# Where the shared expert stands among q, k and V, in a fused attention and expert layer

## The chip, the cores and the metric

The kernel runs on one core of a Trainium2 chip. The metric is the device time of one execution in microseconds (us). It is written engine by engine: TensorE (PE in the rows, its weight loads PEld), VectorE (DVE), ScalarE (ACT), GpSimd (POOL) and SyncE (SP). Each engine works through its own queue in order, and the engines wait for each other by semaphores. DMAs are issued from SyncE's queue and from GpSimd's.

## The reference, cut to what matters

There are 2 x 2048 = 4096 tokens of 256 numbers. A layer norm is followed by two branches that are added to the input: attention with 16 heads of 64, and a mixture of 32 experts (8 chosen per token, at most 512 tokens per expert) with one shared expert beside it.

```
xn = layernorm(x)
Q, K, V = xn @ W_Q + b_Q, xn @ W_K + b_K, xn @ W_V + b_V        # 16 heads x 64
attn    = softmax(Q K^T / 8) V @ W_O + b_O
idx, w  = top8(sigmoid(xn @ router) + bias)                     # experts and weights of each token
buf[slot(token, expert)] = xn[token]                            # slot < 512, else dropped
ye      = (silu(min(g, 7)) * clip(u, -7, 7)) @ down,  g, u = buf @ gate_up
routed  = sum over the token's 8 experts of w * ye[slot]
shared  = (silu(xn @ shared_gate) * (xn @ shared_up)) @ shared_down
out     = x + attn + routed + shared
```

## The kernel before

The program has three stages, one after the other, each a block that all engines enter and leave together: `project_and_route`, `run_experts`, `attend`. The change is in the first alone.

The first stage holds all 4096 tokens in SBUF, as 32 tiles of 128 (`NT`) or 8 chunks of 512 (`NC`). It normalizes them, turns them (`xnT`), and computes the router's scores; VectorE works out the routing. Then TensorE does three kinds of work on `xnT`:

- **q and k** (`qk`), 16 units per chunk, 128 in all. A unit is a pair of heads times 512 tokens. ScalarE takes it from PSUM rounded (`part_hi`), a second engine makes the rest (`part_lo`): GpSimd for chunks 0 to 2 (`ROUTED`), VectorE for chunks 3 to 7. SyncE stores both (`store_qk`). Units go through PSUM banks 4 to 7 and four buffers.
- **the shared expert** (`shared`), 8 chunks. A chunk has four `gate_up` units (banks 0 to 3), which ScalarE and VectorE make into `hid`, and one down projection (banks 4 and 5). VectorE adds the input to it and writes the sum into `base`. There is one `base` buffer, for one chunk; SyncE stores it, and VectorE waits for that store before it writes the next chunk:

```
                wait_pos(dve, base_stored, c * 16)
```

- **V**, 64 units (a tile of 128 tokens times half the heads), through banks 0 to 3. VectorE adds the bias into `v_rows`, which are the four `part_hi` buffers, and SyncE stores them.

Beside this GpSimd scatters the tokens to their experts' rows in `xbuf`, in device memory: for each of the 32 tiles it copies the indices and the tile to a staging buffer (two of them, in turn), then issues 8 indirect DMAs. It reuses a staging buffer when the 8 DMAs that read it have landed. SyncE later waits for all 256 of them (`scattered`) and loads the rows and weights of the first two experts (`load_expert`, three DMAs each), so that the second stage finds them. That wait and these loads stand in SyncE's queue among V's stores, ahead of tile 24 (`EXPERTS_AT`).

The order is written out by hand in each engine's program. On TensorE it is: q and k of chunks 0 to 2, the shared expert, q and k of chunks 3 to 7, V. The other engines' programs follow it. The stage ends when SyncE has seen every store land.

Of the kernel before, what the change touches and what calls it, by code (L numbers as in the profile page):

```python
# [16 lines left out]
NT = TOK // P  # L17
DK = D // P
H, DH = 16, 64
E, K = 32, 8  # L20
# [4 lines left out]
NC = TOK // CH  # L25
TPC = CH // P
# [10 lines left out]
def wait_apart(eng, sem, value, passed):  # L37


    if isinstance(value, int):  # L40
        wait_pos(eng, sem, value)
    else:
        eng.wait_ge(sem, value)
        eng.sem_inc(passed, 1)
# [26 lines left out]
def project_and_route(nc, io, scr, keep, ahead):  # L71
    with ExitStack() as stack:
# [52 lines left out]
        base = key[:, :, :].rearrange("p t e -> p (t e)").rearrange("p (t d) -> p t d", d=D)  # L125
# [20 lines left out]
        counts_read = m.sem("counts_read")  # L146
# [3 lines left out]
        scattered = m.sems("scattered", 2)  # L150
# [20 lines left out]
        ROUTED = 3  # L171
        ZEROS_FIRST = 10
        COUNTS_AT = 7
        EXPERTS_AT = 24

        def qk_units(c):

# [3 lines left out]
        @block.sync  # L181
        def _(sp):
            sp.dma_start(wr[:, :, :], io["wr"]).then_inc(wr_loaded, 16)
            for g in range(4):
                sp.dma_start(x_sb[:, g * XG:(g + 1) * XG, :],
                             io["x"][g * XG * P:(g + 1) * XG * P, :].rearrange("(t p) d -> p t d", p=P)
                             ).then_inc(x_loaded[g], 16)
            for dst, src in ((wq, io["wq"]), (wk, io["wk"]), (wv, io["wv"]), (wg, io["wg"]),
                             (wu, io["wu"]), (wd, io["wd"])):
                sp.dma_start(dst[:, :, :], src).then_inc(weights_loaded, 16)  # L190
            sp.dma_start(bq[:, :], io["bq"]).then_inc(weights_loaded, 16)
            sp.dma_start(bk[:, :], io["bk"]).then_inc(weights_loaded, 16)
            sp.dma_start(bv[:, :], io["bv"].partition_broadcast(P)).then_inc(weights_loaded, 16)
            sp.dma_start(bo[:, :], io["bo"].partition_broadcast(P)).then_inc(weights_loaded, 16)
            sp.dma_start(eb[:, :], io["eb"].partition_broadcast(P)).then_inc(weights_loaded, 16)

            sp.wait_ge(zero_made, 1)
            def zero_rows(g):
                sp.dma_start(scr["xbuf"].rearrange("(g p r) d -> g p (r d)", p=P, r=4)[g], zeros
                             ).then_inc(zero_stored, 16)  # L200

            for g in range(ZEROS_FIRST):
                zero_rows(g)
            sp.dma_start(scr["ye"][SLOTS:SLOTS + P, :], zeros[:, 0:D]).then_inc(zero_stored, 16)

            def store_qk(c):
                for n, u, is_key, pair in qk_units(c):
                    dst = scr["k"].rearrange("(x a) t -> a x t", a=2) if is_key else scr["q"]
                    wait_apart(sp, qk_lo, n + 1, sp_waits)
                    for part, src in ((0, part_hi), (1, part_lo)):  # L210
                        sp.dma_start(dst[part, pair * P:(pair + 1) * P, bass.ds(c * CH, CH)],
                                     src[:, u % 4, :].bitcast(F32)).then_inc(qk_stored[u % 4], 16)

                    if isinstance(n, int) and n % 2 and ZEROS_FIRST + n // 2 < ZR:
                        zero_rows(ZEROS_FIRST + n // 2)

            for c in range(ROUTED):
                store_qk(c)
            with sp.Fori(0, NC) as c:
                wait_apart(sp, base_done, c + 1, sp_waits)  # L220
                sp.dma_start(scr["base"][:, bass.ds(c * TPC, TPC), :], base[:, :, :]).then_inc(base_stored, 16)
            with sp.Fori(ROUTED, NC) as c:
                store_qk(c)
            for t in range(NT):
                if t == EXPERTS_AT:
                    for q in range(2):
                        sp.wait_ge(scattered[q], NT // 2 * K * 16)
                    for e in range(2):
                        load_expert(sp, io, scr, ahead, e, e)
                for half in range(2):  # L230
                    n = 2 * t + half
                    wait_apart(sp, v_summed, n + 1, sp_waits)
                    sp.dma_start(scr["v"][half * 8:half * 8 + 8, :, t, :].rearrange("h p c -> p h c"),
                                 v_rows[:, n % 4, :].rearrange("p (h c) -> p h c", c=DH)
                                 ).then_inc(v_stored[n % 4], 16)

            for n in range(4):
                sp.wait_ge(qk_stored[n], NC * H // 4 * 32)
            for n in range(4):
                sp.wait_ge(v_stored[n], 2 * NT // 4 * 16)  # L240
            sp.wait_ge(base_stored, NC * 16)
            sp.wait_ge(zero_stored, (ZR + 1) * 16)
# [57 lines left out]
        @block.scalar  # L300
        def _(act):
            def sigmoid(c):
                act.wait_ge(logits_done, c + 1)
                wait_pos(act, scores_turned, c - 1)
                nc.scalar.activation(score_T[:, c % 2, :], ps[0:E, 6 + c % 2, :], ACT.Sigmoid
                                     ).then_inc(sigmoid_done, 1)

            for c in range(NC):
                for n in (2 * c, 2 * c + 1):
                    act.wait_ge(xt_ready, n + 1)  # L310
                    nc.scalar.copy(xnT[:, n % 2, c * CH:(c + 1) * CH], ps[:, n % 4, :]).then_inc(xnT_done, 1)
                if c:
                    sigmoid(c - 1)
            sigmoid(NC - 1)
            for half in range(2):
                act.wait_ge(scores_turned, (half + 1) * NC // 2)
                nc.scalar.copy(score[:, half * 16:half * 16 + 16, :],
                               ps[:, 4 + half, :].rearrange("p (t e) -> p t e", e=E)).then_inc(score_done, 1)

            def qk_high(c):  # L320
                for n, u, is_key, pair in qk_units(c):
                    bias = (bk if is_key else bq)[:, pair:pair + 1]
                    act.wait_ge(qk_ready, n + 1)
                    wait_pos(act, qk_stored[u % 4], (c * 4 + u // 4) * 32)
                    nc.scalar.activation(part_hi[:, u % 4, :], ps[:, 4 + u % 4, :], ACT.Identity, bias=bias
                                         ).then_inc(qk_hi, 1)
                    if isinstance(c, int):
                        wait_pos(act, qk_lo, n - 1)
                        nc.scalar.activation(qk_sums[:, u % 2, :], ps[:, 4 + u % 4, :], ACT.Identity, bias=bias
                                             ).then_inc(qk_sum, 1)  # L330

            for c in range(ROUTED):
                qk_high(c)
            with act.Fori(0, NC) as c:
                for u in range(4):
                    act.wait_ge(gu_ready, c * 4 + u + 1)
                    nc.scalar.activation(silu_g[:, u % 2, :], ps[:, 2 * (u % 2), :], ACT.Silu
                                         ).then_inc(silu_done, 1)
            with act.Fori(ROUTED, NC) as c:
                qk_high(c)  # L340

        @block.vector
        def _(dve):
# [102 lines left out]
                                                   x_sb[:, bass.ds(c * TPC + 2 * h, 2), :], ALU.add)  # L446
                last.then_inc(base_done, 1)

            shared(0)
            with dve.Fori(1, NC) as c:  # L450
                shared(c)

            dve.wait_ge(qk_lo, ROUTED * H)
            with dve.Fori(ROUTED, NC) as c:
                for n, u, is_key, pair in qk_units(c):
# [8 lines left out]
            for n in range(2 * NT):  # L464
# [2 lines left out]
                nc.vector.tensor_tensor(v_rows[:, n % 4, :], ps[:, n % 4, :],  # L467
                                        bv[:, (n % 2) * 512:(n % 2 + 1) * 512], ALU.add).then_inc(v_summed, 1)


        @block.tensor
        def _(pe):
# [85 lines left out]

            for c in range(ROUTED):
                qk(c)  # L560
            pe.wait_ge(counts_read, 1)
            gate_up(0, 0)
            pe.wait_ge(qk_lo, ROUTED * H)
            shared(0, True)
            with pe.Fori(1, NC - 1) as c:
                shared(c, True)
            shared(NC - 1, False)
            pe.wait_ge(base_done, NC)
            with pe.Fori(ROUTED, NC) as c:
                qk(c)  # L570
            for n in range(2 * NT):
                t, half = n // 2, n % 2
                wait_pos(pe, v_summed, n - 3)
                for k in range(DK):
                    last = nc.tensor.matmul(ps[:, n % 4, :], xnT[:, k, t * P:(t + 1) * P],
                                            wv[:, k, half * 512:(half + 1) * 512],
                                            start=(k == 0), stop=(k == DK - 1))
                last.then_inc(v_ready, 1)

# [760 lines left out]
```

## Time and profile before

| | |
|---|---|
| time, median of 3 runs | 3202.23 us (3198.93 to 3204.66) |
| the profiled execution | 3201.43 us, its span 3199.8 us |
| TensorE busy | 98% of the span |
| VectorE, ScalarE, GpSimd busy | 81%, 63%, 64% |
| first stage | 0 to about 564.8 us |

The profile shows one execution. Its times count from the span's start. Busy time is what an engine spent in instructions; the idle time before an instruction is given with what released it (in square brackets with an arrow). A queue of an engine (SPq) is where DMAs are issued; "to landing" is from the issue of a DMA until its semaphore is raised.

### The profile page before, as it was taken

What the parts mean: (1) busy time and instruction counts of PE and PEld (TensorE: products, weight loads), DVE (VectorE), ACT (ScalarE), POOL (GpSimd) and SP (SyncE); (2) the same over time, 40 slices, a digit from 0 to 9 for tenths busy, and PEclk for the clock granted to TensorE, in tenths of its full rate; (3) what the DMA queues carried; (4) which work ended last, traced back from release to release, by engine and by line L of the source; (5) the groups of instructions that cost most, each with busy time, mean ns of one, the idle gap of its engine ahead of it and who ended that gap; (6) DMA issues with size and microseconds to landing.
All of it is one profiled execution on the core that took longest, in us unless ns stands there. A gap on an engine that the chain in (4) does not pass through costs nothing.

```text
span 3199.8 us, 54780 instructions
## 1 busy us (share of the span) xinstructions
PE 3123.8 (98%) x13956; PEld 1649.6 (52%) x13956; DVE 2586.8 (81%) x2773; ACT 2025.2 (63%) x3797; POOL 2042.6 (64%) x2148
## 2 busy tenths in 40 slices
PE   7999999998899999999999999999999999999997
PEld 3355444555455555555555555555555555555553
DVE  7711444334999999999999999999999999999994
ACT  4511420334777777777777777777777777777774
POOL 3877773011577777767767667676766776776775
PEclk9999999999999999999999999999999999999999
DMA  8921887664878888888778878988888887887885
GB/s 303 356 90 44 313 264 179 206 229 164 214 202 205 205 206 204 207 206 212 197 199 205 202 191 210 249 208 204 205 210 209 204 200 197 205 202 192 200 206 152
DMA packets 319007, 660.44 MB, mean 206 GB/s; under 512 B 120750, under 2 KB 170681, under 8 KB 318545
## 3 DMA queue, kind: packets, MB, share of 16 engines
q1 hardware_dynamic: 289744, 601.31, 71.2%
q0 software_dynamic: 29184, 58.22, 5.6%
q8 instruction: 33, 0.54, 0.1%
q14 instruction: 46, 0.37, 0.0%
HBM read 198.37 MB, written 159.51 MB: 112 GB/s over the span
## 4 chain that ended last, share of the span: by engine, by line
PE 71%; DVE 1%; DMA 1%; SPq 1%; issue 1%; ACT 0%; POOL 0%; ACTq 0%; DVEq 0%; POOLq 0%
PE at_ps L1095 28%; PE at_ps L1127 27%; PE at_ps L1142 9%; PE at_ps L1108 7%; DMA at_moved<-at_blocks 1%; SPq L922 1%; DVE at_blocks L1241 1%; DVE at_half_max L1224 0%; ACT at_prob L1178 0%; ACT at_scaled L1190 0%; DVE at_neg_max L1229 0%; POOL at_acc L1052 0%; SPq L782 0%; ACT at_turned_sb L1166 0%; SPq L789 0%
## 5 line engine op out<-in xcount | busy, mean ns | idle before, releaser
L1178 ACT ACTIVATE at_prob<-at_ps,at_neg_max 128x1024 f32<-128x1024 f32 x1024 | 1147.4, 1121 | 316.7 <-DVE at_neg_max L1229 288.5
L1224 DVE TENSOR_REDUCE at_half_max<-at_ps 128x1 f32<-128x1024 f32 x1024 | 1206.1, 1219 | 104.9 <-PE at_ps L1095 89.2
L1241 DVE STREAM_TRANSPOSE at_blocks<-at_prob 128x1664 f32<-128x1664 f32 x512 | 974.9, 1904 | 9.7 <-ACT at_prob L1178 8.6
L1037 POOL COPY at_moved<-at_blocks 32x1664 f32<-32x1664 f32 x512 | 802.4, 1567 | 155.0 <-POOL at_total L1061 55.7
L1095 PE MATMUL at_ps<-ahead_k_hl,ahead_q_hh 128*128 128x512 f32 x2048 | 850.1, 415 | 22.0 <-ACT at_prob L1178 15.4
L1127 PE MATMUL at_ps<-at_moved,at_v 128*64 128x512 f32 x3328 | 856.2, 593 | 0.0
L1095 PE MATMUL at_ps<-ahead_k_hl,ahead_q_ll 128*128 128x512 f32 x2048 | 806.4, 394 | 0.0
L1052 POOL TENSOR_TENSOR at_acc<-at_acc,at_scaled 128x256 f32<-128x256 f32 x512 | 374.5, 731 | 323.6 <-ACT at_scaled L1190 207.9
L1095 PEld LDWEIGHTS at_ps<-ahead_k_hl,ahead_q_hh 128*128 128x128 f32 x2048 | 387.2, 189 | 92.9 <-ACT at_prob L1178 21.9
L1190 ACT ACTIVATE at_scaled<-at_ps,at_inv 128x256 f32<-128x256 f32 x512 | 241.8, 472 | 304.0 <-PE at_ps L1142 300.6
L1127 PEld LDWEIGHTS at_ps<-at_moved,at_v 128*64 128x64 f32 x3328 | 256.3, 137 | 342.5 <-issue 288.0
L1095 PEld LDWEIGHTS at_ps<-ahead_k_hl,ahead_q_ll 128*128 128x128 f32 x2048 | 388.7, 190 | 67.4
L1108 PEld LDWEIGHTS at_ps<-keep_ident,at_prob 128*128 128x128 f32 x1536 | 160.8, 142 | 413.2 <-issue 365.9
L1142 PE MATMUL at_ps<-ahead_dn,ahead_xe 128*64 128x256 f32 x2048 | 334.7, 405 | 3.8 <-ACT at_scaled L1190 2.4
L289 POOL DMA_INDIRECT xbuf<-pr_ebase,pr_stage_i x256 | 249.6, 975 | 100.3 <-issue 72.2
L1108 PE MATMUL at_ps<-keep_ident,at_prob 128*128 128x128 f32 x1536 | 281.6, 292 | 2.8 <-ACT at_scaled L1190 2.8
L1127 PE MATMUL at_ps<-at_turned_sb,at_v 128*64 128x512 f32 x768 | 247.4, 603 | 3.6 <-DMA at_moved<-at_blocks 2.5
L1166 ACT COPY at_turned_sb<-at_ps 128x384 f32<-128x384 f32 x512 | 241.8, 472 | 6.4 <-PE at_ps L1108 3.7
L1178 ACT ACTIVATION_READ_ACCUMULATOR at_prob<-at_ps,at_neg_max 128x1 f32 x1024 | 204.0, 199 | 1.4 <-issue 1.4
L1142 PEld LDWEIGHTS at_ps<-ahead_dn,ahead_xe 128*64 128x64 f32 x2048 | 102.6, 135 | 188.5 <-issue 184.3
L1017 POOL DMA_INDIRECT ahead_gu<-ye,at_g_index x128 | 132.3, 1034 | 77.4 <-POOL at_g_gain L1013 28.1
L647 POOL DMA_DIRECT2D ye<-ahead_ye x32 | 24.2, 756 | 238.8 <-ACT ahead_ye L664 235.6
(112 smaller groups left out, 2589.2 us busy)
## 6 DMA issues: line engine op xcount, KB each, us to landing
at_moved<-at_blocks SPq DMA_DIRECT2D x1536, 208.0 KB
ahead_k_hl<-k_parts SPq DMA_DIRECT2D x64, 512.0 KB, 9.0
ahead_q_hh<-q_parts SPq DMA_DIRECT2D x128, 256.0 KB, 4.2
ahead_q_ll<-q_parts SPq DMA_DIRECT2D x128, 256.0 KB, 5.4
xbuf<-pr_zeros SPq DMA_DIRECT2D x32, 512.0 KB, 3.9
q_parts<-pr_part_hi SPq DMA_DIRECT2D x64, 256.0 KB
q_parts<-pr_part_lo SPq DMA_DIRECT2D x64, 256.0 KB
k_parts<-pr_part_hi SPq DMA_DIRECT2D x64, 256.0 KB
```

Of the source, the lines that this page charges most:

```text
L289: nc.gpsimd.indirect_dma_start(out=scr["xbuf"][:, :], out_offset=bass.IndirectOffsetOnAxis(ap=stage_i[:, q, k:k + 1], axis=0), in_=stage_x ...
L1037: nc.gpsimd.tensor_copy(moved[r * 32:(r + 1) * 32, parity, r, :, :, :], blocks[r * 32:(r + 1) * 32, parity, r, :, :, :]).then_inc(diag_don ...
L1052: nc.gpsimd.tensor_tensor(acc[:, t, :], acc[:, t, :], scaled_sb[:, t % RING, :], ALU.add).then_inc(added, 1)
L1095: last = nc.tensor.matmul(ps[:, bank, :], q[:, g % 2, j * P:(j + 1) * P], k_hl[:, side, c * CH:(c + 1) * CH], start=first, stop=not first)
L1108: last = nc.tensor.transpose(ps[:, TURN_BANK, j * P:(j + 1) * P], prob[:, s["s"] % 2, t * P:(t + 1) * P], keep["ident"][:, :])
L1127: last = nc.tensor.matmul(ps[side:side + DH, PV_BANK, :], v[:, t, :], p_T, start=(place == 0 and n < 2), stop=(place == GT - 1 and n >= le ...
L1142: last = nc.tensor.matmul(ps[side:side + DH, TURN_BANK, 0:D], oT[:, g % 2, j * P + side:j * P + side + DH], wo[:, s["out_side"], :], start ...
L1166: nc.scalar.copy(turned_sb[:, parity, :, :, j, :], ps[:, TURN_BANK, 0:TURNED * P].rearrange("p (t r c) -> p t r c", r=QD, c=32)).then_inc( ...
L1178: nc.scalar.activation(prob[:, i % 2, half * 1024:(half + 1) * 1024], ps[:, banks[0]:banks[1], :].rearrange("p b c -> p (b c)"), ACT.Exp, ...
L1190: nc.scalar.activation(scaled_sb[:, t % RING, :], ps[:, TURN_BANK, 0:D], ACT.Identity, scale=inv[:, t:t + 1]).then_inc(scaled, 1)
L1224: nc.vector.tensor_reduce(half_max[:, i % 2, half:half + 1], ps[:, banks[0]:banks[1], :], AX.XY, ALU.max).then_inc(max_step, 1)
L1241: nc.vector.transpose(blocks[:, parity, :, j, :, :].rearrange("p c t k -> p t c k"), prob[:, (s["s"] - 1) % 2, 0:MOVED * P].rearrange("p ( ...
```

## The change

q and k of all chunks come first, then V, then the shared expert; the programs of TensorE, VectorE, ScalarE and SyncE are put in that order. The shared expert's first gate unit waits for V's last sum, since they share banks. `EXPERTS_AT` is gone: SyncE's wait for the scatter and the expert loads come behind all of V's stores, and the eight stores of `base` come behind those.

```diff
@@ SyncE
             for c in range(ROUTED):
                 store_qk(c)
-            with sp.Fori(0, NC) as c:
-                wait_apart(sp, base_done, c + 1, sp_waits)
-                sp.dma_start(scr["base"][:, bass.ds(c * TPC, TPC), :], base[:, :, :]).then_inc(base_stored, 16)
             with sp.Fori(ROUTED, NC) as c:
                 store_qk(c)
             for t in range(NT):
-                if t == EXPERTS_AT:
-                    for q in range(2):
-                        sp.wait_ge(scattered[q], NT // 2 * K * 16)
-                    for e in range(2):
-                        load_expert(sp, io, scr, ahead, e, e)
                 for half in range(2):
...
+            for q in range(2):
+                sp.wait_ge(scattered[q], NT // 2 * K * 16)
+            for e in range(2):
+                load_expert(sp, io, scr, ahead, e, e)
+            with sp.Fori(0, NC) as c:
+                wait_apart(sp, base_done, c + 1, sp_waits)
+                sp.dma_start(scr["base"][:, bass.ds(c * TPC, TPC), :], base[:, :, :]).then_inc(base_stored, 16)
@@ TensorE
             for c in range(ROUTED):
                 qk(c)
-            pe.wait_ge(counts_read, 1)
-            gate_up(0, 0)
-            pe.wait_ge(qk_lo, ROUTED * H)
-            shared(0, True)
-            with pe.Fori(1, NC - 1) as c:
-                shared(c, True)
-            shared(NC - 1, False)
-            pe.wait_ge(base_done, NC)
             with pe.Fori(ROUTED, NC) as c:
                 qk(c)
+            pe.wait_ge(counts_read, 1)
             for n in range(2 * NT):
...
+            pe.wait_ge(v_summed, 2 * NT)
+            gate_up(0, 0)
+            pe.wait_ge(qk_lo, NC * H)
+            shared(0, True)
+            with pe.Fori(1, NC - 1) as c:
+                shared(c, True)
+            shared(NC - 1, False)
```

On VectorE the loop over `shared(c)` goes from ahead of the q and k loop to behind V's sums, and on ScalarE the loop over the gates (`ACT.Silu`) goes behind `qk_high` of chunks 3 to 7.

How the instructions move is shown at two places. The first is SyncE's queue at the end of the stage; `pr_scattered` are the scatter's semaphores, `pr_key` is the tile that holds `base`. Before, V's stores with the expert loads among them:

```order
L222 COMPARE_AND_BRANCH
L233 DMA v_rows<-pr_part_hi 128x8x64 [waits pr_v_summed] x48
L588 DMA ahead_xe<-xbuf 128x4x256 [waits pr_scattered1,pr_scattered0]
L590 DMA ahead_gu<-in_gu 128x512
L592 DMA ahead_dn<-in_dn 128x256
L588 DMA ahead_xe<-xbuf 128x4x256
L590 DMA ahead_gu<-in_gu 128x512
L592 DMA ahead_dn<-in_dn 128x256
L233 DMA v_rows<-pr_part_hi 128x8x64 [waits pr_v_summed] x16
```

And of the change, at the same place (lines are some three lower):

```order
L218 COMPARE_AND_BRANCH
L224 DMA v_rows<-pr_part_hi 128x8x64 [waits pr_v_summed] x64
L585 DMA ahead_xe<-xbuf 128x4x256 [waits pr_scattered1,pr_scattered0]
L587 DMA ahead_gu<-in_gu 128x512
L589 DMA ahead_dn<-in_dn 128x256
L585 DMA ahead_xe<-xbuf 128x4x256
L587 DMA ahead_gu<-in_gu 128x512
L589 DMA ahead_dn<-in_dn 128x256
L231 UNCONDITIONAL_BRANCH
L231 ISA
L233 ISA [waits pr_base_done]
L233 DMA base<-pr_key 128x1024
```

All 64 stores of V are ahead of the wait now, and the loop of base stores, which stood ahead of q's and k's last five chunks, is behind the wait and the loads.

The second place is VectorE behind the routing work. Before, there stood chunk 0 of the shared expert (L439 is a product into `hid`, L444 a half of the write of `base`), then the loop over the other chunks:

```order
L432 TENSOR_REDUCE keep_gain<-pr_tables 128x32 [waits pr_route_step]
L439 TENSOR_TENSOR pr_tables<-pr_score,pr_ps 128x512 [waits pr_silu_done] x4
L444 TENSOR_TENSOR pr_key<-pr_ps,pr_x 128x512 [waits pr_down_ready]
L444 TENSOR_TENSOR pr_key<-pr_ps,pr_x 128x512
L450 UNCONDITIONAL_BRANCH
L450 ISA
L439 TENSOR_TENSOR pr_tables<-pr_score,pr_ps 128x512 [waits pr_down_ready,pr_silu_done]
```

Of the change, the same instructions behind V's last sum (L461), the loop with its wait for the store of `base`:

```order
L461 TENSOR_TENSOR pr_part_hi<-pr_ps,pr_bv 128x512 [waits pr_v_stored3,pr_v_ready]
L437 TENSOR_TENSOR pr_tables<-pr_score,pr_ps 128x512 [waits pr_silu_done] x4
L442 TENSOR_TENSOR pr_key<-pr_ps,pr_x 128x512 [waits pr_down_ready]
L442 TENSOR_TENSOR pr_key<-pr_ps,pr_x 128x512
L465 UNCONDITIONAL_BRANCH
L465 ISA
L437 TENSOR_TENSOR pr_tables<-pr_score,pr_ps 128x512 [waits pr_down_ready,pr_silu_done]
...
L34 REGISTER_ALU [waits pr_down_ready]
L442 ISA [waits pr_base_stored]
L442 TENSOR_TENSOR pr_key<-pr_ps,pr_x 128x512
```

The shared expert's instructions on VectorE are the same as before; they stand behind V's sums and are the last of the stage there.

## Rows read from the trace of the kernel before

**Rows 1.** The page: span; busy times and shares of span; TensorE's granted clock.

```profile
span 3199.8 us, 54780 instructions
...
PE 3123.8 (98%) x13956; PEld 1649.6 (52%) x13956; DVE 2586.8 (81%) x2773; ACT 2025.2 (63%) x3797; POOL 2042.6 (64%) x2148
...
PEclk9999999999999999999999999999999999999999
```

**Rows 2.** Windows: stretch, its length, busy us (instructions) by engine, clock, DMA.

```profile
142.86:311.48 168.62, 165.81 (x513) 96.92 (x511) 30.37 (x46) 31.90 (x44) 121.77 (x147) 1.00 0.23 82
313.40:450.83 137.43, 137.43 (x321) 60.90 (x321) 59.37 (x79) 54.27 (x79) 101.00 (x122) 1.00 0.85 304
450.83:560.70 109.87, 109.87 (x257) 48.45 (x255) 44.01 (x64) 0.69 (x1) 45.64 (x55) 1.00 0.79 180
```

**Rows 3.** TensorE by time: start, us, what [idle before <-what ended it].

```profile
147.85 1.98 PE L539 MATMUL pr_ps<-pr_xnT,pr_wg 128*128 128x512 f32 x4 [1.40 <-POOL pr_part_lo L274]
...
304.31 7.17 PE L554 MATMUL pr_ps<-pr_wd,pr_tables 128*128 128x256 f32 x32 [1.41 <-DVE pr_tables L439]
...
313.40 1.98 PE L528 MATMUL pr_ps<-pr_xnT,pr_wq 128*128 x4 [1.92 <-DVE pr_key L444]
...
564.82 1.27 PE L717 MATMUL ex_ps<-keep_ident,ahead_xe 128*128 128x128 f32 x8 [3.96 <-PEq L72]
...
567.19 6.25 PE L727 MATMUL ex_ps<-ex_xeT,ahead_gu 128*128 128x512 f32 x8 [1.10 <-ACT ex_xeT L658]
...
575.99 3.70 PE L727 MATMUL ex_ps<-ex_xeT,ahead_gu 128*128 128x512 f32 x8 [1.67 <-ACT ex_xeT L658]
```

**Rows 4.** The scatter line: ns min/median/max, first and last start; idle before.

```profile
L289 POOL DMA_INDIRECT xbuf<-pr_ebase,pr_stage_i x256: 966/973/1253, 149.3 to 513.7; - x128
...
  issue: 72.2, 224
  POOL pr_ebase L285: 28.1, 32
```

**Rows 5.** Two stretches of 50 us: the scatter line alone; then all engines.

```profile
200.00:250.00 50.00, 34.92 (x36) 1.00 0.16 54
350.00:400.00 50.00, 34.31 (x36) 1.00 0.87 311
...
200.00:250.00 50.00, 50.00 (x163) 30.69 (x162) 8.57 (x13) 9.55 (x13) 37.04 (x44) 1.00 0.16 54
350.00:400.00 50.00, 50.00 (x118) 22.21 (x117) 21.80 (x29) 20.22 (x30) 36.97 (x46) 1.00 0.87 311
```

**Rows 6.** SyncE and VectorE around the six expert loads.

```profile
534.64 0.50 SPq L588 DMA_DIRECT2D ahead_xe<-xbuf  x1
...
538.07 23.92 SPq L233 DMA_DIRECT2D v_rows<-pr_part_hi  x16
...
544.35 1.47 DVE L467 TENSOR_TENSOR pr_part_hi<-pr_ps,pr_bv 128x512 f32<-128x512 f32 x2 [3.36 <-DMA v_rows<-pr_part_hi]
```

**Rows 7.** Stores of base and, last row, landing of V's stores.

```profile
L221 SPq DMA_DIRECT2D base<-pr_key x8: 332/332/357, 170.3 to 313.2; - x8
...
DMA to landing us min/median/max: 2.6/2.7/3.2
...
DMA to landing us min/median/max: 2.5/2.6/6.4
```

**Rows 8.** Window behind the stage's end, TensorE alone, with clock.

```profile
566.00:572.00 6.00, 4.90 (x7) 0.50 0.72 257
```

**Rows 9.** End of the last shared chunk: VectorE's base write, SyncE's store.

```profile
311.72 1.29 DVE L444 TENSOR_TENSOR pr_key<-pr_ps,pr_x 128x512 f32<-128x512 f32 x2 [7.47 <-PE pr_ps L554]
...
313.24 0.33 SPq L221 DMA_DIRECT2D base<-pr_key  x1
```

**Rows 10.** DMA queues, 160 to 180 and 340 to 360 us: packets, MB, share.

```profile
q0 software_dynamic: 672, 1.84, 26.1%
...
q1 hardware_dynamic: 3331, 6.04, 82.8%
```

More of the change, by code:

```diff
@@ L173, in project_and_route @@
         COUNTS_AT = 7
-        EXPERTS_AT = 24
         def qk_units(c):
@@ L333, in _ @@
                 qk_high(c)
+            with act.Fori(ROUTED, NC) as c:
+                qk_high(c)
             with act.Fori(0, NC) as c:
@@ L338, in _ @@
                                          ).then_inc(silu_done, 1)
-            with act.Fori(ROUTED, NC) as c:
-                qk_high(c)
         @block.vector
@@ L447, in shared @@
                 last.then_inc(base_done, 1)
-            shared(0)
-            with dve.Fori(1, NC) as c:
-                shared(c)
             dve.wait_ge(qk_lo, ROUTED * H)
@@ L468, in _ @@
                                         bv[:, (n % 2) * 512:(n % 2 + 1) * 512], ALU.add).then_inc(v_summed, 1)
+            shared(0)
+            with dve.Fori(1, NC) as c:
+                shared(c)
         @block.tensor
```

## The prediction, made before the changed kernel ran

> **What bounds the kernel now.** I began with the page: TensorE is busy for 98% of the span and the clock is granted in full in nearly all of it [rows 1], so whatever lengthens TensorE's own chain lengthens the kernel. Then the stretches that the change reorders [rows 2]. TensorE runs three blocks of work without a break: the shared expert from 142.86 to 311.48 us, the last five chunks of q and k (80 units) to 450.83, and V (64 units) to 560.70. In the first it is busy for 165.8 of 168.6 us, in the others for all of it. The next stage, the experts, begins at 564.82 [rows 3]. So the stretch from 142.86 to 564.82 is paced by TensorE, and its order alone would decide nothing. The idle pieces in it are small: 1.40 us at 147.85 (GpSimd's last low halves), 1.41 before the last down projection at 304.31, 1.92 before q and k at 313.40, and about 4.1 at the stage's end [rows 3].
>
> Under it a second chain runs that has nothing to do with TensorE: the scatter of the routed rows. GpSimd issues 256 indirect DMAs, the first at 149.3, the last at 513.7 us; each takes 0.97 us, and what stands before them is issue time (72.2 us before 224 of them, 0.32 each) and 0.88 us behind the staging copy, once per tile of 128 tokens, 32 times [rows 4]. No DMA and no semaphore of another engine shows among its releasers, so its pace is GpSimd's own: 36 issues in 50 us beside the shared expert, and 36 beside q and k [rows 5]. In the kernel before nobody waits for it: SyncE comes to its wait for the scatter at 534.6 us, some 20 us after the last issue ended at 514.7 [rows 4, 6].
>
> The question is therefore who stands behind the wait for the scatter in the new order. SyncE's queue is in order. Before, the eight stores of the base chunks lie far ahead of that wait. Now they lie behind it, and the loads of the experts too.
>
> **The change part by part.** No operation is added or removed on any engine; all durations are those of the rows.
>
> *q, k and V come first.* Chunk 3 of q and k starts at 142.86 where the first gate product starts now. A unit takes 137.43 / 80 = 1.72 us. The fourth one waits for the last low half of chunk 2, which GpSimd has ready at 147.8 [rows 3]; TensorE comes to it at 142.86 + 3 x 1.72 = 148.0. I take 0.3 us for this, bounds 0 and the 1.40 of today's wait. Then 80 units at today's 137.43 us end at 280.6, and V at today's 109.87 us at 390.5. VectorE's last V sum (0.2 us until it starts, 44.01 / 64 = 0.69, and 0.2 to be seen) [rows 2] lets the shared expert start at 391.6.
>
> *The shared expert until it blocks.* The eight base stores go from 170.3 to 313.2 us [rows 7], so a chunk takes 20.41 us of TensorE: four gate/up units and one down projection. A gate/up unit has the 8 matmul rows of two q or k units, 3.43 us. VectorE writes base chunk 0 and hands it to SyncE, which stands at the wait for the scatter. VectorE may overwrite the one base buffer only when chunk 0 is stored. So it stops ahead of base chunk 1, and the products that it owes to chunk 2 stop with it. TensorE can still issue ten gate/up units (a unit needs the product of two units earlier, and the eight of chunks 0 and 1 are made) and two down projections: 2 x 20.41 + 2 x 3.43 = 47.7 us. It stands still from 439.3 us.
>
> *The stall.* It ends like this. The last indirect DMA leaves GpSimd at 514.70. Its landing is not in the trace; nearest is a V store of that stretch, 2.6 us [rows 7]: 517.3 (bounds 0 and 6.4, the longest of those stores). Then six expert loads, from 534.64 to 538.02 today, 3.4 us: 520.7 [rows 6]. The store of base chunk 0 goes behind them. Alone such a store lands in 2.7 us [rows 7]; the V store that today stands behind the same six loads (issued 538.07) has VectorE waiting until 544.35, 6.3 us [rows 6]. I take 6.3, since the place is the same; the bounds are 2.7 and 6.3. At 527.0 VectorE writes base chunk 1 (1.29 us) and the first product of chunk 2 (0.7, like a V sum), and TensorE goes on at 529.1. The stall is 529.1 - 439.3 = 89.8 us, in which no engine but GpSimd works.
>
> A delay of q, k or V costs nothing: it shortens the stall by as much. That is the cover for the one new overlap, the stores of q and k beside the densest part of the scatter (below).
>
> *What is left.* The shared expert has 168.62 - 1.40 = 167.2 us of chain; 47.7 are done, 119.5 remain: 648.6. TensorE restarts at half speed: after today's idle of 4 us at the stage's end the granted clock is 0.50 (the lower level, 1.2 GHz) from 566 to 572 [rows 8], and 8 matmul rows take 6.25 us there where the same 8 take 3.70 at the upper level [rows 3]. One such restart more: 2.5 us, bounds 0 and 5; TensorE ends at 651.1. At the end of the stage comes now the last base chunk instead of a V store: 0.24 us from the end of the last down projection (304.31 + 7.17) to VectorE, 1.52 until the store is issued (311.72 to 313.24) [rows 3, 9], and 3.3 us until the experts start (today V's last sum ends 0.9 us behind 560.70, and the experts' first matmul follows its store by 3.2 us; a base store lands 0.1 later): 5.1, where it is 4.1 today. The experts start at 656.2 instead of 564.8.
>
> Their first loads have landed long before, and all that they and attention read is stored; nothing behind this point is moved. So the stage's 91.4 us stay in the end.
>
> The sum, as losses: 89.8 stall, 2.5 clock, 1.0 longer tail, 1.1 at V's end, 0.3 at the start; as gains: the waits of 1.40 and 1.92 us. Together 91.4. The profiled execution took 3201.4 us (span 3199.8 and 1.6 around it), the median of the three runs is 3202.2. So 3292.8 by the profile's own time, 3293.6 against the median.
>
> **Rivals.**
>
> *The scatter gets out of the way (ends on the other side: no change).* The stall vanishes if the last row is stored by about 427 us, that is 88 us sooner; then base chunk 0 lands before VectorE asks for its buffer at 436. This needs 256 issues in 278 us, 1.09 us each instead of 1.42. What could do it is GpSimd being held back by VectorE today. Against it: in 200 to 250 us VectorE is busy for 8.6 us, in 350 to 400 for 21.8, and GpSimd issues 36 indirect DMAs in both [rows 5]. Time: -1.40 - 1.92 + 0.3 + 1.1 + 1.0 = -0.9 us, 3201, which is no change. Here a page of the Trainium skill bears on it: "GPSIMD Engine Reference" says in "1. Specifications" that GpSimd's SBUF interfaces are shared with VectorE, with contention when a VectorE instruction has two SBUF inputs. By that rule a silent VectorE during the stall would let the last scatters go faster and the stall end sooner; by the rows it changes nothing that can be seen here, and the sum goes by the rows.
>
> *The scatter ends later.* Now the stores of q and k fall on its first 140 us, in which it moves most. From 160 to 180 us its queue takes 26.1% of the DMA engines; q's and k's stores take 82.8% [rows 10]. Together 109%: for some 50 us more is asked for than there is. If all of the excess fell on the scatter it would be 0.09 x 50 = 4.5 us late, if it were starved for longer, 10 to 12. Each microsecond goes straight to the end: 3298 to 3305. Against it: the scatter may have 16 DMAs under way, waits only for those of two tiles ago, and VectorE, ScalarE and TensorE would be held up instead, at no cost. The Trainium skill, "DMA: Bandwidth & Descriptors", section "Queues, rings and completion order", has each DMA engine take turns between its queues, packet by packet; by that the scatter, asking for less than half, would not be late at all.
>
> *The stall is there but shorter or longer by the small terms*: the landing, the store behind the loads and the clock. All at their lower ends, -2.6 - 3.6 - 2.5 = -8.7: 3284. That is the forecast's own range at its lower end; the landing at 6.4 and two such restarts give +6.3, 3299 at the upper.
>
> **How the numbers follow.** The forecast has 0.82, the late scatter 0.12, the scatter out of the way 0.02; 0.04 are for a stall much shorter for a reason that I don't see, half of which would still be slower. I predict 3293.5. The range of 3282 to 3307 holds the forecast and most of the late scatter. About 0.2%, 6.4 us, is what a measurement of this kernel can tell from no change: slower 0.96, within 0.2% 0.03, faster 0.01.
>
> **What would show it.** Right: one idle piece of TensorE of about 90 us from about 439, ended by a VectorE product that waited for the store of base chunk 0; VectorE and ScalarE silent beside it; GpSimd's last indirect DMA near 514; SyncE's long wait in front of the expert loads; V's end near 390; the granted clock at 0.50 for some microseconds near 529. Wrong: a last indirect DMA well off 514, base store 0 ahead of 515, or no idle piece of TensorE above 5 us. If q, k and V end at 400 and not at 390, the stall must be 10 us shorter and the end the same.

## The result, and the profile after

The changed kernel takes 3291.3 us (median of 8 runs, 3289.6 to 3300.0), the kernel before 3200.3 (median of 8). The ratio is 1.0284, 95% interval 1.0273 to 1.0295: 91 us slower. 3293.5 was predicted. The profiled execution took 3288.4 us, 1.3 less than the lowest of the eight; its span is 3286.7 us, 86.9 above the span before.

The page of the changed kernel: span, busy times, and the rows of 40 slices (each 82 us) for TensorE, VectorE and the granted clock.

```profile
span 3286.7 us, 54780 instructions
...
PE 3129.4 (95%) x13956; PEld 1649.9 (50%) x13956; DVE 2587.6 (79%) x2773; ACT 2027.2 (62%) x3797; POOL 2045.6 (62%) x2148
...
PE   7999945999899999999999999999999999999998
...
DVE  8744301133599999999999999999999999999995
...
PEclk9999977999899999999999999999999999999999
```

TensorE's busy time grew by 5.6 us only (3123.8 before, [rows 1]), its share fell from 98% to 95%. The loss stands in slices 6 and 7 of 40: TensorE at tenths 4 and 5, VectorE at 0 to 1. The granted clock fell there too; in the row before it shows 9 throughout [rows 1].

The stretches of the change (length, then busy us and instructions of TensorE, its weight loads, VectorE, ScalarE, GpSimd, then clock, DMA share, GB/s): chunks 3 to 7 of q and k with the bounds that were predicted for them, V's, and 50 us out of the stall.

```profile
142.86:280.60 137.74, 134.57 (x308) 56.57 (x307) 57.20 (x77) 54.87 (x81) 101.02 (x121) 1.00 0.99 351
280.60:390.50 109.90, 109.90 (x257) 48.64 (x256) 44.73 (x65) 3.34 (x4) 79.36 (x96) 1.00 0.77 175
450.00:500.00 50.00, 0.00 (x0) 0.00 (x0) 0.00 (x0) 0.00 (x0) 35.33 (x42) 0.50 0.03 4
```

V keeps TensorE busy in full, like before. In q and k's stretch it is busy for 134.6 of 137.7 us, where it had no idle time before [rows 2]: they took longer. In the third row nothing runs but GpSimd.

TensorE by time, at the places that were predicted: the start of the shared expert, the last unit ahead of the stall, the first two behind it, the last down projection, the experts.

```profile
395.43 1.98 PE L536 MATMUL pr_ps<-pr_xnT,pr_wg 128*128 128x512 f32 x4 [0.78 <-DVE pr_part_hi L461]
...
441.96 1.88 PE L536 MATMUL pr_ps<-pr_xnT,pr_wu 128*128 x4
...
526.96 3.62 PE L536 MATMUL pr_ps<-pr_xnT,pr_wg 128*128 x4 [83.12 <-DVE pr_tables L437]
530.41 1.88 PE L536 MATMUL pr_ps<-pr_xnT,pr_wu 128*128 x4
...
640.34 7.17 PE L551 MATMUL pr_ps<-pr_wd,pr_tables 128*128 128x256 f32 x32 [1.41 <-DVE pr_tables L437]
652.46 1.94 PE L714 MATMUL ex_ps<-keep_ident,ahead_xe 128*128 128x128 f32 x8 [4.95 <-PEq L72]
655.50 5.91 PE L724 MATMUL ex_ps<-ex_xeT,ahead_gu 128*128 128x512 f32 x8 [1.10 <-ACT ex_xeT L655]
```

One idle piece of 83.12 us, from 443.8 (441.96 + 1.88) to 526.96, released by VectorE's product. The experts start at 652.46 instead of 564.82 [rows 3]: 87.6 us.

SyncE's issues, then VectorE's instructions, around the same stretch:

```profile
385.10 10.67 SPq L224 DMA_DIRECT2D v_rows<-pr_part_hi  x7
514.86 0.38 SPq L585 DMA_DIRECT2D ahead_xe<-xbuf  x1
...
517.33 0.43 SPq L589 DMA_DIRECT2D ahead_dn<-in_dn  x1
518.20 8.72 SPq L233 DMA_DIRECT2D base<-pr_key  x2
...
419.81 1.29 DVE L442 TENSOR_TENSOR pr_key<-pr_ps,pr_x 128x512 f32<-128x512 f32 x2 [9.03 <-PE pr_ps L551]
...
430.73 0.69 DVE L437 TENSOR_TENSOR pr_tables<-pr_score,pr_ps 128x512 f32<-128x512 f32 x1 [2.75 <-ACT pr_score L337]
525.02 1.29 DVE L442 TENSOR_TENSOR pr_key<-pr_ps,pr_x 128x512 f32<-128x512 f32 x2 [93.60 <-DMA base<-pr_key]
```

Here the chain can be read backwards. VectorE stands for 93.60 us ahead of its write of base chunk 1, until the store of base chunk 0 has landed (525.02). (For the first nine of them TensorE had not yet finished chunk 1's down projection.) That store was issued at 518.20, although chunk 0 was written by 421.1. What lay ahead of it in SyncE's queue were six loads from 514.86 on, and ahead of them this wait (the same queue's waits from 380 to 520 us: in total, times, longest):

```profile
SPq L228 <- DMA xbuf<-pr_ebase,pr_stage_i: 119.0, 1, 119.0
```

SyncE stood for 119 us for the scatter's last DMAs. And the scatter itself, its line over the whole span and then alone in two stretches of 50 us, one beside V and one with all other engines silent:

```profile
L287 POOL DMA_INDIRECT xbuf<-pr_ebase,pr_stage_i x256: 968/974/1254, 147.7 to 512.7; - x128
...
340.00:390.00 50.00, 33.81 (x36) 1.00 0.74 158
450.00:500.00 50.00, 33.19 (x34) 0.50 0.03 4
```

Its pace is that of before [rows 4, 5]: the last issue ends at 513.65 (512.68 + 0.97) instead of 514.70, since the first one started 1.6 us earlier. It issues 36 and 34 in 50 us.

### The profile page after: what moved, and what is told of

Its sections match the earlier page's. It is cut to its first block, busy times and chain, and to the rows that moved or that the text cites. A ratio compares the mean times of both kernels' runs of the same rounds, so it can differ in the third digit from the quotient of the medians.

```text
span 3286.7 us, 54780 instructions
## 1 busy us (share of the span) xinstructions
PE 3129.4 (95%) x13956; PEld 1649.9 (50%) x13956; DVE 2587.6 (79%) x2773; ACT 2027.2 (62%) x3797; POOL 2045.6 (62%) x2148
## 4 chain that ended last, share of the span: by engine, by line
PE 69%; issue 1%; DVE 1%; POOL 1%; DMA 0%; ACT 0%; SPq 0%; POOLq 0%; ACTq 0%
PE at_ps L1092 28%; PE at_ps L1124 26%; PE at_ps L1139 9%; PE at_ps L1105 7%; DVE at_half_max L1221 0%; DMA ahead_xe<-ye,at_g_index 0%; DVE at_blocks L1238 0%; SPq L919 0%; POOL at_moved L1034 0%; DMA at_moved<-at_blocks 0%; POOL at_acc L1049 0%; ACT at_scaled L1187 0%; ACT at_prob L1175 0%; POOL ahead_xe L1014 0%; ACT ahead_xe L1210 0%
## 5 line engine op out<-in xcount | busy, mean ns | idle before, releaser
L1092 PEld LDWEIGHTS at_ps<-ahead_k_hl,ahead_q_hh 128*128 128x128 f32 x2048 | 387.7, 189 | 91.1 <-ACT at_prob L1175 20.4
L337 ACT ACTIVATE pr_score<-pr_ps 128x512 f32<-128x512 f32 x32 | 19.1, 597 | 324.5 <-PE pr_ps L536 324.5
```

The source lines that it names most:

```text
L1092: last = nc.tensor.matmul(ps[:, bank, :], q[:, g % 2, j * P:(j + 1) * P], k_hl[:, side, c * CH:(c + 1) * CH], start=first, stop=not first)
```

## The experiments

The theory: SyncE's queue is in order, the store of base chunk 0 stands behind the wait for the scatter, and with one base buffer everything of the shared expert behind it stops. The main rival: the order itself costs, by whatever V, q and k do to the scatter or it to them. Ratios below are to the kernel before on the same chip, with 95% intervals.

**The base stores ahead of the wait.** Only SyncE's program is changed:

```diff
+            with sp.Fori(0, 6) as c:
+                wait_apart(sp, base_done, c + 1, sp_waits)
+                sp.dma_start(scr["base"][:, bass.ds(c * TPC, TPC), :], base[:, :, :]).then_inc(base_stored, 16)
             for q in range(2):
                 sp.wait_ge(scattered[q], NT // 2 * K * 16)
             for e in range(2):
                 load_expert(sp, io, scr, ahead, e, e)
-            with sp.Fori(0, NC) as c:
+            with sp.Fori(6, NC) as c:
```

> The changed kernel with one thing moved: SyncE stores the base chunks 0 to 5 behind V's stores, then waits for the scatter and loads the experts, then stores chunks 6 and 7. TensorE, VectorE and ScalarE as in the change. Theory (the loss is the store of base chunk 0 standing behind the wait for the scatter): the idle piece of 83 us goes, V ends near 394.6 us as in the change, the shared expert follows in 167.2 us without a break, the experts start near 567.6 us where they start at 564.8 before; the time is 3203 us, 0.1% above before. Rival (the order itself costs, with V and q and k beside the scatter): the time stays above 3230 us. Second rival (the scatter is what TensorE or the stage's end waits for in any case): the stage still cannot end before the scatter, which is over at 514 us, so this one gives the same as the theory here.

Measured: 3204.5 us, ratio 1.0012 (1.0003 to 1.0021). TensorE at the start of the shared expert and at the start of the experts:

```profile
396.15 1.98 PE L539 MATMUL pr_ps<-pr_xnT,pr_wg 128*128 128x512 f32 x4 [0.78 <-DVE pr_part_hi L464]
...
568.18 1.94 PE L717 MATMUL ex_ps<-keep_ident,ahead_xe 128*128 128x128 f32 x8 [4.97 <-PEq L72]
```

No idle piece between them exceeds the 1.41 us ahead of the last down projection. The experts start at 568.18, 3.4 us behind before's, where 2.8 were expected. So the place of the base stores in one queue is 87 of the 91 us (0.0284 - 0.0012 of 3200), and everything else in the change is some 4.

**All base stores first, the loads last.**

```diff
+            with sp.Fori(0, NC) as c:
+                wait_apart(sp, base_done, c + 1, sp_waits)
+                sp.dma_start(scr["base"][:, bass.ds(c * TPC, TPC), :], base[:, :, :]).then_inc(base_stored, 16)
             for q in range(2):
                 sp.wait_ge(scattered[q], NT // 2 * K * 16)
             for e in range(2):
                 load_expert(sp, io, scr, ahead, e, e)
-            with sp.Fori(0, NC) as c:
...
```

> As the run before, but all eight base stores stand ahead of the wait for the scatter, and the six expert loads come last. Theory: no stall in the shared expert either; but the loads are issued only behind the last base store, near 563 us, so the first expert waits for its rows about 3 us longer: 3206 us. Rival (the order itself costs): above 3230 us. The difference to the run before is the price of late expert loads, expected 2 to 5 us.

Measured: 3207.7 us, ratio 1.0024 (1.0015 to 1.0033). The first expert's start now ends a wait for a load:

```profile
571.27 1.97 PE L714 MATMUL ex_ps<-keep_ident,ahead_xe 128*128 128x128 f32 x8 [7.97 <-DMA ahead_dn<-in_dn]
```

The wait grew from 4.97 to 7.97 us, 3.0 as expected; the medians differ by 3.2.

**Two base buffers.** SyncE's order is the change's.

```diff
-        base = key[:, :, :].rearrange("p t e -> p (t e)").rearrange("p (t d) -> p t d", d=D)
+        bases = [s[:, :, :].rearrange("p t e -> p (t e)").rearrange("p (t d) -> p t d", d=D) for s in (key, weight)]
...
-                wait_pos(dve, base_stored, c * 16)
+                wait_pos(dve, base_stored[q], i * 16)
```

> The changed kernel, SyncE's order included, with two base buffers in turn instead of one (the second is the routing weights' tile, free by then), each with its own semaphore for its stores. Theory (VectorE blocks on the one buffer): VectorE can write chunks 0 and 1 and blocks ahead of chunk 2, so TensorE gets one more chunk done, 20.4 us; the idle piece is 83.1 - 20.4 = 62.7 us, its end stays at 527 us, and the time is 3291.3 - 20.4 = 3271 us. Rival (TensorE or SyncE wait for the scatter in some other way than through this buffer): unchanged at 3291 us.

Measured: 3268.5 us, ratio 1.0211 (1.0196 to 1.0227). The loops run over pairs of chunks, c = 2 i + q. Its waits (in total, times, longest):

```profile
DVE pr_key L446 <- DMA base<-pr_key: 71.8, 1, 71.8
...
PE pr_ps L542 <- DVE pr_tables L441: 61.3, 1, 61.3
```

The write of base waits 71.8 us instead of 93.6, TensorE 61.3 instead of 83.1: 21.8 us less, where 20.4 were expected. One chunk is 20.6 of them (TensorE starts a down projection every 20.64 us); V ended 1.6 us later in this execution than in the change's, which shortens the idle piece too, and TensorE restarted 0.4 us later (527.40). The median fell by 22.8. The one buffer is where the wait reaches the engines.

**A shorter scatter.** `SC` is 14 instead of `NT // 2` = 16 pairs of tiles, in GpSimd's loop and in both waits for the scatter. The routed rows of the last four tiles of 128 tokens are left out.

> The changed kernel with the rows of 28 of the 32 token tiles scattered, so that the last four tiles' routed rows are left out of the computation. A tile takes 11.43 us of GpSimd (365.0 / 32 = 11.4), so the scatter ends 45.6 us sooner, at 468. Theory: the idle piece is 83.1 - 45.6 = 37.5 us and the time 3245.7 us: each microsecond of the scatter goes to the end. Rival (the stall ends by something else, such as SyncE's own queue): less than 20 us is gained.

Measured: 3244.8 us, ratio 1.014 (1.0125 to 1.0156). GpSimd's last issue and TensorE's restart:

```profile
465.17 0.97 POOL L288 DMA_INDIRECT xbuf<-pr_ebase,pr_stage_i  x1 [0.30 <-issue]
...
480.06 3.78 PE L537 MATMUL pr_ps<-pr_xnT,pr_wg 128*128 x4 [35.78 <-DVE pr_tables L438]
```

The scatter's last issue ends at 466.1, 47.5 us sooner, and the idle piece is 47.3 us shorter, the time 46.5. Microsecond for microsecond, the scatter's end goes to the kernel's.

**Why q and k took longer.** With four tiles scattered (`SC` = 2) the stall cannot occur, and the scatter is over at 193 us. The routed rows of the other 28 tiles are left out here and in the next run.

> The changed kernel with the rows of only 4 of the 32 token tiles scattered (the other tiles' routed rows are left out of the computation), so that the scatter is over near 193 us, ahead of every wait for it. Two things: there must be no stall, and the chunks 3 to 7 of q and k run almost alone on the DMA engines. Theory (the 3.5 us that they lost in the change are DMA engines shared with the scatter's dense first part, whose share was 26%): at most 1 us is lost, since only the first 45 us still have a scatter beside them; V ends at 391 to 392 us instead of 394.6, and the time is 3200 to 3202 us. Rival (the loss comes from the hand-over of the low halves from GpSimd to VectorE at chunk 3, or from ScalarE): V ends at 394.6 us again and the time is 3203 to 3205 us.

Measured: 3204.2 us, ratio 1.0011 (1.0002 to 1.0021), the rival's time, and V ended at 394.3 us, the rival's end too. So far the theory on this point had missed. But the run had left the densest part of the scatter just where it was. Its two stretches:

```profile
142.86:193.00 50.14, 48.30 (x108) 19.05 (x107) 18.02 (x24) 19.28 (x29) 36.00 (x43) 1.00 1.00 360
193.00:280.60 87.60, 87.32 (x204) 38.31 (x203) 39.53 (x53) 36.15 (x53) 0.00 (x0) 1.00 0.87 326
```

Of the 2.1 us that TensorE is idle here, 1.8 lie ahead of 193 us, where the DMA share is 1.00; in the change 2.9 of 3.2. So the scatter was next kept away from q and k altogether:

```diff
+            pool.wait_ge(qk_lo, NC * H)
             pool.wait_ge(index_done, 1)
             pool.wait_ge(zero_stored, (ZR + 1) * 16)
```

> The run with 4 scattered tiles (the other tiles' routed rows left out), and GpSimd waits for the last low half of q and k before it scatters them, so that no scatter lies beside q and k at all. The run before it kept just the four densest tiles there: from 143 to 193 us the DMA engines were taken to 99.7% (75.9% by the stores, 23.8% by the scatter), and all of TensorE's waits fell in that stretch. Theory (DMA engines shared with the scatter cost q and k the 3.5 us): the 80 units take 137.4 to 138 us, V ends at 391 to 392 us, and the time is 2 to 3 us below the run with 4 tiles. Rival (hand-over of the low halves, or a backlog of stores from chunks 0 to 2): V ends at 394 us again.

Measured: 3199.0 us, ratio 0.9993 (0.9983 to 1.0002), 5.2 us below the run with the scatter beside q and k, where 2 to 3 were expected. The experts start at 563.6 us instead of 567.1: 3.5 us of it are in this stage, and the rest is not accounted for. The same two stretches:

```profile
142.86:193.00 50.14, 50.09 (x117) 22.08 (x117) 20.85 (x28) 21.78 (x32) 3.65 (x3) 1.00 0.91 341
193.00:280.60 87.60, 87.60 (x205) 38.76 (x204) 38.33 (x52) 35.06 (x51) 0.00 (x0) 1.00 0.82 306
```

TensorE is busy in full, the share is 0.91, and V ends at 390.8, where 390.5 had been predicted for the change. The hand-over of the low halves at chunk 3 and the stores of chunks 0 to 2 are in this run as well and cost nothing. It is the scatter beside the stores, and what it slows is their landing. For one of the four kinds of stores, from 143 to 193 us, with the scatter (the changed kernel) and without it (count, size, median us from issue to landing):

```profile
q_parts<-pr_part_lo SPq DMA_DIRECT2D x14, 256.0 KB, 3.9
...
q_parts<-pr_part_lo SPq DMA_DIRECT2D x16, 256.0 KB, 2.7
```

VectorE's instruction for a low half takes 0.75 us in both, so VectorE's own work is not slower.

**Another order: V in the middle.** q and k of chunks 0 to 2, shared expert, V, q and k of chunks 3 to 7; the scatter's wait and the loads stand ahead of the stores of chunk 7.

```diff
-            pe.wait_ge(base_done, NC)
-            with pe.Fori(ROUTED, NC) as c:
-                qk(c)
             for n in range(2 * NT):
...
+            pe.wait_ge(base_done, NC)
+            with pe.Fori(ROUTED, NC) as c:
+                qk(c)
```

> Another order: q and k of chunks 0 to 2, shared expert, V, q and k of chunks 3 to 7, with the wait for the scatter and the expert loads in SyncE's queue ahead of the stores of chunk 7. V needs none of the banks of the last down projection, so TensorE need not wait for VectorE's last base write (1.92 us); q's and k's stores meet a scatter that moves little, as before. Behind the last unit stand ScalarE, VectorE and a store instead of VectorE and a store, 1 us more. Theory (only waits between the blocks and the DMA share of the scatter matter): the experts start at about 564 us, the time is 0 to 1.5 us below before, which cannot be told from no change. Rival (late stores or loads come to stand at the stage's end): up to 5 us above before.

Measured: 3205.8 us, ratio 1.0018 (1.0009 to 1.0027). TensorE's one wait among the last five chunks, and the start of the experts:

```profile
545.55 1.98 PE L531 MATMUL pr_ps<-pr_xnT,pr_wq 128*128 x4 [0.75 <-DVE pr_part_lo L468]
...
564.45 1.54 PE L720 MATMUL ex_ps<-keep_ident,ahead_xe 128*128 128x128 f32 x8 [4.89 <-PEq L72]
```

The stage did end 0.4 us sooner than before's 564.82, less than the 0.8 expected, since 0.75 us were lost at 545.55, behind the stores that followed the loads. Yet the median is 6.6 us longer, more than even the rival had (up to 5). In the profiled execution 2.8 us show in the span, all in attention (from the start of its first matmul to that of the last 2416.7 us, 2413.3 before). No instruction there is changed. The cause stays open.

**And with the low half's wait moved.** The wait for GpSimd's last low half stands ahead of the first down projection instead of ahead of the second gate unit.

```diff
-            pe.wait_ge(qk_lo, ROUTED * H)
             shared(0, True)
...
+                if isinstance(c, int) and c == 0:
+                    pe.wait_ge(qk_lo, ROUTED * H)
                 pe.wait_ge(hid_done, c * 4 + 4)
```

> The run before this one, and TensorE waits for GpSimd's last low half only ahead of the first down projection, which is where it needs the banks, and not ahead of the shared expert's second gate unit. Theory: the 1.40 us at 147.85 us go too, the experts start at about 562.5 us, and the time is 2 to 3 us below before, 0.08%, at the edge of what can be measured. Rival: the wait moves to the down projection, no gain.

Measured: 3202.7 us, ratio 1.001 (1.0001 to 1.0019): not faster than before, where 2 to 3 us less were expected. The experts start at 564.20 instead of the expected 562.5, and 0.59 of the 1.40 us at the front had come back as a wait for VectorE. The same edit on the kernel before:

> The kernel before with one wait moved: TensorE waits for GpSimd's last low half only ahead of the first down projection. Theory: the 1.40 us idle at 147.85 us shrink to the 0.6 us that were left in the order with V in the middle, the experts start 0.5 to 1.5 us earlier, and the time is 1 us below before, which cannot be told from no change. Rival (the time behind the stage grows when its end is moved, as in the two runs with V in the middle, whose stage ended sooner and whose time was longer): 3 us or more above before.

Measured: 3200.7 us, ratio 0.9997 (0.9988 to 1.0006), no change. TensorE behind the wait that was moved:

```profile
150.88 1.98 PE L539 MATMUL pr_ps<-pr_xnT,pr_wg 128*128 128x512 f32 x4 [1.31 <-DVE pr_tables L439]
```

The third gate unit waits 1.31 us for VectorE's first product instead, where 0.6 were expected; GpSimd's wait had covered that one. The experts start at 564.37, 0.45 us sooner. The rival is out: a stage that ends sooner does not by itself lengthen what follows. No version run here beats the kernel before by more than a measurement can tell.

## Why the prediction was right, and where its steps were off

**The mechanism** was right: SyncE's in-order queue, the wait for the scatter, the one base buffer, TensorE blocked after ten gate/up units and two down projections. The runs above separate each link: the place of the stores, the buffer, the scatter's end.

**q, k and V.** This step missed. V was said to end at 390.5 us and ended at 394.6. The 80 units were priced at today's 137.43 us and 0.3 for the first wait; they took 141.8 (142.86 to 284.62), 4.0 us more than that. The overlap had been named, and that VectorE, ScalarE and TensorE might be held up by it, but it was priced for the scatter alone. It fell on the stores. DMA queues from 143 to 193 us (packets, MB, share of 16 engines), and what ScalarE waited for from 142 to 660 us:

```profile
q1 hardware_dynamic: 7490, 13.83, 75.7%
q0 software_dynamic: 1477, 4.06, 24.1%
```

```profile
ACT pr_part_hi L323 <- DMA k_parts<-pr_part_lo: 37.1, 33, 2.5
ACT pr_part_hi L323 <- DMA q_parts<-pr_part_lo: 34.6, 33, 2.1
```

In the kernel before, the same line waited 1.4 us for such stores from 142 to 660 us, and 10.9 us in the run whose scatter waits for q and k. What is late next is the low half, and with it TensorE, at three places above all:

```profile
165.18 1.98 PE L525 MATMUL pr_ps<-pr_xnT,pr_wk 128*128 x4 [1.08 <-DVE pr_part_lo L452]
...
178.49 1.98 PE L525 MATMUL pr_ps<-pr_xnT,pr_wq 128*128 x4 [0.57 <-DVE pr_part_lo L452]
...
192.46 1.98 PE L525 MATMUL pr_ps<-pr_xnT,pr_wk 128*128 x4 [0.93 <-DVE pr_part_lo L452]
```

The rival "the scatter ends later" forecast 4.5 us for the scatter if all the excess fell on it. The scatter was not late at all. The Trainium skill, "DMA: Bandwidth & Descriptors", section "Queues, rings and completion order", has each DMA engine take turns between its queues; the trace agrees, as the smaller stream kept its pace at a share of 24.1% and the larger was held to 75.7%, where it has 90.9% without the scatter. As predicted, the later end of V cost nothing in the change, because the stall became shorter by as much. In the first experiment, without a stall, it shows.

**The stall**, 89.8 us predicted, 83.1 measured. Of the 6.7 us, 4.5 are the later start (TensorE stopped at 443.8 and not 439.3), and 2.1 the sooner end (526.96 and not 529.1), but for rounding. Of the 4.5, 3.8 are the shared expert's later start (395.43 and not 391.6); the other 0.7 are mostly the price of a chunk. It was taken from the eight base stores, whose last interval has one gate/up unit less, as 20.41 us; TensorE takes 20.64. The end, by its terms: the last indirect DMA 1.0 us sooner; 1.2 us from its end to the first load instead of 2.6; loads 3.3 instead of 3.4; the store of base behind them 6.8 us (518.20 to 525.02) instead of 6.3; 1.9 to TensorE instead of 2.1. Pricing the store by the V store that had stood behind the same loads was good to 0.5 us, while such a store alone lands in 2.6 to 2.7.

**The clock.** In windows of TensorE around the restart (length, busy, granted clock, DMA share, GB/s):

```profile
524.00:526.00 2.00, 0.00 (x0) 0.50 0.05 20
526.00:528.00 2.00, 1.04 (x2) 0.50 0.31 125
528.00:530.00 2.00, 2.00 (x4) 0.50 0.34 137
```

The clock was at its lower level of 1.2 GHz when TensorE restarted, and back at the upper one from 532 to 534 (granted 1.00). The first four matmul rows took 3.62 us instead of 1.88: 1.7 us, of a predicted 2.5 within 0 and 5. The restart at the experts was there before and is there now (8 rows in 5.91 us, 6.25 before).

**The tail** was 4.95 us, 5.1 predicted (4.1 before). The stage as a whole: 87.6 us longer, 91.4 predicted. The 3.7 us between the experts' start at 652.46 and the forecast of 656.2 are the sooner end of the stall (2.1), the clock (0.8), 0.7 us of TensorE's work that came ahead of the stall and not behind it, and 0.15 of the tail. Behind the stage the span is 0.7 us shorter, so the profiled execution confirms 87 us. The medians are 91.0 us apart; that they meet the forecast of 91.4 more closely than the trace does is chance: the profiled execution of the change lies 2.9 us below its median, and that of the kernel before 1.1 above.

**GpSimd and a silent VectorE.** GpSimd issued 34 indirect DMAs in 50 us with VectorE, ScalarE and TensorE silent and 36 beside V, so it did not speed up in the stall, and the sum was right to go by the rows. The prediction took the rule of the Trainium skill, "GPSIMD Engine Reference", "1. Specifications", to speak for a speed-up. It did not look at the inputs: the contention that it named is with VectorE instructions that have two SBUF inputs, and V's sums read one tile from PSUM and one from SBUF. No run here tests the rule.

## What to carry to other kernels

When blocks of work change places, read each in-order queue that they share, the DMA issue queue first, and ask which wait the moved stores now stand behind; with a single buffer one late store stops every engine that feeds it. A stall whose end is set by another chain swallows all small delays ahead of it, so its length is best worked out as the difference of two times, not as a sum of costs. A transfer moved beside a busy stream must be priced on both sides: here the small stream kept its pace and the large one paid.

## What the runs showed of the hardware that was not expected

The stores of q and k were slowed by a scatter that took 24% of the DMA engines' time, and not the reverse: GpSimd's issue held its 1.43 us per DMA (365 us for 256) beside a share of 1.00, beside 0.74 and beside 0.03. Attention alone took from 2411.3 to 2418.6 us in the eleven profiled executions, whose instructions there are the same; no run here says why. One execution of a kernel says little about a few us: the kernel before by itself took from 3196.9 to 3208.6 us.
